# An attention decoder block on eight cores: the column sums move behind the V projection of the next head, into the bank of the K projection

## What was changed

The column sums of head h are issued at the end of iteration h, directly behind the V projection of head h+1, instead of behind the first two score tiles of head h+1. They are written to the second half of `k_ps`, so they wait until VectorE has made the low part of K (`k_split`) and no longer for the copy of V; the next K projection waits for the values that read them. The V projection no longer waits for those values. The column sums of the last two heads stay where they were.

```diff
         def colsum_bank(h):
 
 
-            return (vc_ps if h < LAST - 1 else k_ps if h < LAST else score_bank(LAST, 0))[:, OWN:2 * OWN]
+            return (k_ps if h < LAST else score_bank(LAST, 0))[:, OWN:2 * OWN]
...
             def column_sums(h):
                 if h < LAST - 1:
 
+                    pe.wait_ge(k_split, h + 2)
+                if h == LAST - 1:
                     wait(pe, val_ready, h)
-                    pe.wait_ge(v_copied, h + 2)
                 if h == LAST:
...
             def next_values(h):
 
                 pe.wait_ge(v_copied, h)
-                wait(pe, val_ready, min(h, LAST - 1) - 1)
                 project(V, h, v_ps, own).then_inc(v_proj, 1)
 
             for h in range(LAST):
                 scores(h, 0)
                 scores(h, 1)
-                if h > 0:
-                    column_sums(h - 1)
-
                 project(Q, h + 1, q_ps[:, :], slice(0, SQ)).then_inc(q_proj, 1)
                 scores(h, 2)
                 scores(h, 3)
+
+                wait(pe, val_ready, h)
                 project(K, h + 1, k_ps[:, :], slice(0, SQ)).then_inc(k_proj, 1)
                 if h > 0:
                     out_projection(h - 1)
                 if h + 1 < LAST:
                     next_values(h + 1)
+                    column_sums(h)
```

## The program it belongs to

```python
def _L0_attn_ref(x, w_qkv, w_o):           # 16 heads of 128, no mask
    qkv = jnp.einsum('bsh,hf->bsf', x, w_qkv).reshape(b, s, 3, N_HEADS, D_HEAD)
    q, k, v = (qkv[:, :, i].transpose(0, 2, 1, 3) for i in range(3))
    scores = jnp.einsum('bhqd,bhkd->bhqk', q, k) / jnp.sqrt(jnp.float32(D_HEAD))
    probs = jax.nn.softmax(scores, axis=-1)
    values = jnp.einsum('bhqk,bhkd->bhkd', probs, v)   # column sums of probs, times v
    values = values.transpose(0, 2, 1, 3).reshape(b, s, N_HEADS * D_HEAD)
    return jnp.einsum('bsf,fh->bsh', values, w_o)

x = x + _L0_attn_ref(_layernorm(x), w_qkv, w_o)        # x: (4, 512, 512)
x = x + _L0_xattn_ref(_layernorm(x), ctx, mask)        # 64 memory rows
x = x + _L0_ffn_ref(_layernorm(x), ...)                # 512x512 with 16 low-rank experts, top 2
```

## Baseline

| what | before |
|---|---|
| time, median of 3 runs | 224.85 us (224.65 to 225.19) |
| profiled execution: time, span of the slowest core | 225.54 us, 223.9 us |
| TensorE busy, share of the chain that ended last | 96%, 89% |
| VectorE, ScalarE, GpSimd busy | 64%, 54%, 61% |
| granted TensorE clock, cores 0 to 7 | 0.999 to 1.000 |
| longest listed waits of TensorE | 1.6 us for `xT` (L452), 1.4 us for `ones` (L513), 1.2 us in two for `norm_buf` (L435) |
| cadence of the column sums (L491) | 98.85 and 110.09 us: 11.24 us per head |

### One profiled run, no edit

How to read it: one execution, slowest core, us unless ns; L and a number is a source line. 1 busy time by engine, 2 the same in 40 slices (tenths; PEclk the granted TensorE clock), 3 DMA queues, 4 the chain that set the end, 5 groups by cost and what they waited for, 6 DMA issues and landing times.

```text
span 223.9 us, 4345 instructions; the slowest of 8 cores (222.5 to 223.9 us)
## 1 busy us (share of the span) xinstructions
PE 215.5 (96%) x1114; PEld 181.2 (81%) x1114; DVE 142.9 (64%) x324; ACT 121.6 (54%) x275; POOL 137.7 (61%) x146
## 2 busy tenths in 40 slices
PE   7599999999999999999999999999999999998995
PEld 6389888888888888888888888888888888676884
DVE  2475776575757665757884747474747477468473
ACT  2345776464646565656475656575656555155110
POOL 2426576767686979696978686868697924010500
PEclk9999999999999999999999999999999999999999
DMA  5944405784918060605050506050501010000002
GB/s 130 285 147 142 143 1 97 206 202 165 258 46 247 36 190 0 187 0 192 1 189 3 188 1 188 1 192 1 187 13 37 1 49 0 0 0 3 1 4 94
DMA packets 7609, 21.42 MB, mean 96 GB/s; under 512 B 1632, under 2 KB 2016, under 8 KB 7456
## 3 DMA queue, kind: packets, MB, share of 16 engines
q1 hardware_dynamic: 7296, 21.13, 31.6%
q10 hardware_dynamic: 288, 0.00, 0.1%
HBM read 20.61 MB, written 0.52 MB: 94 GB/s over the span
## 4 chain that ended last, share of the span: by engine, by line
PE 89%; DMA 3%; DVE 2%; ACT 2%; issue 1%; SPq 0%; POOL 0%; DVEq 0%; ACTq 0%; POOLq 0%
PE score_ps L458 19%; PE q_ps L429 6%; PE q_ps L430 6%; PE k_ps L430 6%; PE k_ps L429 6%; PE q_ps L431 6%; PE k_ps L431 6%; PE out_ps L429 3%; PE out_ps L430 3%; PE out_ps L431 3%; PE vc_ps L431 3%; PE vc_ps L430 3%; PE vc_ps L429 3%; DMA w_raw<-in_w_first 3%; PE k_ps L452 1%
## 5 line engine op out<-in xcount | busy, mean ns | idle before, releaser
L353 POOL TENSOR_TENSOR w_sp<-w_raw,w_sp 128x512 fp32r<-128x512 f32 x47 | 62.9, 1342 | 9.3 <-ACT w_sp L709 6.1
L886 DVE TENSOR_REDUCE negm<-score_ps 128x1 f32<-128x512 f32 x63 | 43.1, 690 | 33.8 <-PE score_ps L458 33.7
L743 ACT ACTIVATE E<-score_ps,negm 128x512 f32<-128x512 f32 x63 | 43.3, 691 | 25.6 <-DVE negm L886 25.4
L458 PE MATMUL score_ps<-qk 128*128 128x512 f32 x189 | 48.4, 391 | 0.0
L458 PEld LDWEIGHTS score_ps<-qk 128*128 128x128 f32 x189 | 34.4, 188 | 6.7 <-issue 0.2
L709 ACT ACTIVATE w_sp<-w_raw 128x512 fp32r<-128x512 f32 x48 | 30.0, 625 | 5.9 <-DMA w_raw<-in_w_first 5.9
L905 DVE SCALAR_TENSOR_TENSOR acc<-E,rz,acc 128x256 f32<-128x256 f32 x45 | 26.2, 582 | 8.2 <-DVE rz L893 8.2
L350 POOL TENSOR_TENSOR acc_sp<-acc,ones 128x256 fp32r<-128x256 f32 x15 | 9.2, 614 | 28.4 <-DVE acc L905 28.4
L429 PE MATMUL q_ps<-xT,w_sp 128*128 128x512 f32 x60 | 23.5, 392 | 0.0
L430 PE MATMUL q_ps<-xT,w_sp 128*128 128x512 f32 x60 | 23.5, 392 | 0.0
L431 PE MATMUL q_ps<-xT,w_sp 128*128 128x512 f32 x60 | 23.3, 389 | 0.0
(11 more groups left out here) (212 smaller groups left out, 422.4 us busy)
## 6 DMA issues: line engine op xcount, KB each, us to landing
w_raw<-in_wqkv SPq DMA_DIRECT2D x15, 768.0 KB, 5.8
wo_raw<-in_wo SPq DMA_DIRECT2D x16, 256.0 KB, 3.5
x_rows<-in_x SPq DMA_DIRECT2D x4, 256.0 KB, 5.1
W_raw<-in_WT SPq DMA_DIRECT2D x1, 1024.0 KB, 8.1
w_raw<-in_w_first SPq DMA_DIRECT2D x3, 256.0 KB, 7.6
xaw_raw<-in_xaw SPq DMA_DIRECT2D x1, 640.0 KB, 6.6
BT_raw<-in_BT SPq DMA_DIRECT2D x1, 512.0 KB, 5.8
bias_b<-in_bias SPq DMA_DIRECT2D x1, 256.0 KB, 4.7
```

Of the source, the lines that this page charges most:

```text
L353: return nc.gpsimd.tensor_tensor(dst, src, hi.bitcast(fp32), ALU.subtract)
L458: return nc.tensor.matmul(score_bank(h, t)[:, :], qk[:, h % 2, 0, fq, t * P:(t + 1) * P], qk[:, h % 2, 1, fk, :], start=start, stop=stop)
L743: nc.scalar.activation(E[:, h % 2, t], score_bank(h, t)[:, :], ACT.Exp, bias=negm[:, h % 2, t:t + 1], accum_out=zsum[:, h % 2, t:t + 1])\
L886: nc.vector.tensor_reduce(negm[:, h % 2, t:t + 1], score_bank(h, t)[:, :], AX.X, ALU.max, negate=True).then_inc(max_ready, 1)
```

## Measured

Run time went up by 0.55%.

| | before | after |
|---|---|---|
| time, median of 8 runs each | 224.94 us (224.65 to 225.59) | 226.33 us (225.42 to 226.88) |
| ratio after / before | | 1.0055, 95% interval 1.0036 to 1.0074 |
| profiled execution: time, span of the slowest core | 225.54 us, 223.9 us | 226.42 us, 224.8 us |
| median of the eight cores' spans | 223.0 us | 223.85 us |

The change made the kernel 0.55% slower, 1.24 us by the ratio (1.39 us between the medians); 225.95 us was predicted. In the later runs cores 4 to 7 had a mean granted clock of 0.97 to 0.99 in nearly every execution of every kernel, that of before too, so they are compared by the spans of those among cores 0 to 3 that had a mean clock of 0.998 or more.

What follows compares the result with a forecast made beforehand. The prediction took TensorE, busy for 96% of the span, to set the time from first head to last. One stop in head 0 added 1.1 us: 224.85 + 1.1 = 225.95 us, range 225.3 to 226.6.

Steps and rivals of the forecast that it cites:

- TensorE has no slack in the loop, so a delay in head 0 reaches the end: Loop over heads: TensorE, busy 96% of the span, has no later idle time, so head 1's scores' 1.1 us delay persists.
- The stop costs 0.84 + 0.19 + 0.05 = 1.1 us: Head 0: TensorE waits 0.84 us for GpSimd's low part, plus 0.19 exposed weight load and about 0.05 handover.
- A usual head has 0.79 us of room and loses nothing: Usual head: GpSimd's split ends at 96.67, the column sums' turn comes at 97.46, so nothing is lost.
- Head 3, with 0.22 us of room, loses 0.1 us at most: Head 3: the split ends at 63.52, the column sums' turn comes at 63.74; loss 0.1 us at most.
- No gain stands against it; the earlier Q projection is paid back: Loop: earlier column sums help nothing, as VectorE is occupied and TensorE does not wait for them; later scores offset earlier Q.
- The sum, 225.95 us: Whole kernel: 224.85 + 1.1 = 225.95 us; slower by over 0.2% was given 80%.
- The strongest counter-case of the prediction: Head 0's split ends earlier or tail slack absorbs the delay: time stays at 224.9 us; within 0.2% was given 15%.

## Looking back

### Why the time rose as predicted, and where the sum was off

**The main cause** is one stop of TensorE in the first iteration. Behind the V projection of head 1 the column sums of head 0 are due, but GpSimd ends the split of their operand (the low part that they read) 0.8 us later; iteration 0 has no output projection to fill the time. The timeline of the changed kernel shows the scores of head 1 starting 1.07 us late on the slowest core, and its list of waits has 0.8 us for `acc_sp` on all eight. With this head alone changed, cores at full clock took 1.03 us more than before (223.63 against 222.60 us); with this head alone undone they took no more than before (222.55 us). In every kernel in which the column sums of head 0 had to wait they started 0.14 to 0.15 us behind the end of that split on the cores at full clock, even where four filler matmuls stood in front of them. The share of busy time hides the stop: TensorE is at 96% in both.

**Point by point.**

- *TensorE has no slack in the loop, so a delay in head 0 reaches the end.* Right. The delay of iteration 0 was 1.13 us (11.00 against 9.87 us), and the loop became 1.0 to 1.2 us longer.
- *The stop costs 0.84 + 0.19 + 0.05 = 1.1 us.* Right in the sum. By the parts of core 1 the split was 29.55 - 28.73 = 0.82 us late, the weight load began 0.12 us after that, and about 0.13 us went by until the pace of before was reached (0.82 + 0.12 + 0.13 = 1.07). The handover was more than twice the estimate, the exposed weight load less. What that instruction loads is `ones`, which was ready long before; it stands behind the wait all the same. A second wait that the change adds, for the low part of K, had no term: it ended 0.22 us behind the turn (28.95 against 28.73) and was hidden by the longer one. The Trainium skill, "TensorE: Matmul & The Clock Gate", section "Step-by-step: what each phase is for", says that TensorE pulls weight loads ahead of matmuls in flight. The trace agrees where nothing waits (in iteration 6 the load of the column sums starts with the last V matmul, at 97.32), and in iteration 0 the load came only 0.12 us after the split had ended, at 29.67.
- *A usual head has 0.79 us of room and loses nothing.* Right: 0.79 us was left in iteration 6 of the changed kernel too.
- *Head 3, with 0.22 us of room, loses 0.1 us at most.* Too low for half of the cores. Iteration 3 took 11.24 us before and 11.32 to 11.33 on four cores, 11.47 to 11.48 on the other four, so up to 0.25 us. The column sums did not wait there: on core 1 the split ended at 63.31 and they started on time, at 63.53. But their weight load came 0.12 us behind the split, at 63.43, and not with the last V matmul, and behind them the first score matmul of the next head was 0.19 us late (0.03 on the other four cores) and the second another 0.07 (on all). With 0.44 us of room, in iteration 1, 0.03 us was lost, with 0.79 us nothing. Why the delay falls behind the column sums is not shown.
- *No gain stands against it; the earlier Q projection is paid back.* This step failed. It put the new place at no gain, and there was one. Before, the Q projection directly behind the column sums took 2.75 us, and behind score tiles it takes 2.72. An iteration without a delay took 11.22 us instead of 11.24, which over some ten iterations gives 0.2 us back. With one score tile left between V projection and column sums it was 11.21 us, and that kernel, with a wait of 0.35 us in head 0, ended within 0.1 us of before at full clock (222.67 against 222.60 us).
- *The sum, 225.95 us.* Head 3 and this gain nearly cancel, so at full clock the change costs 0.87 us by the spans and 1.0 to 1.2 by the loop, near the forecast. The median was 226.33 us, 0.4 us more. What the sum had no term for is the clock: in five of the eight executions of the changed kernel at least one core had a mean clock of 0.988 to 0.991 and a span of 224.5 to 225.0 us, against 223.1 to 224.2 on all others but one (225.2). In the profiled one the last part of the kernel ran at 0.81 on two cores and cost them 1.0 us. The three executions without such a core took 225.42, 225.88 and 226.88 us. So the sum was of the right size for the stop, and that the median came so close to it rests in part on luck: three terms that it put at nothing, the loss in iteration 3, the gain of pace and the clock, were small or of opposite sign. That the change brings the clock about is not shown in these executions: of those of before only one has its clocks recorded, and it had none of it. In later sessions, on cores whose clock was low with every kernel, it was lower by 0.005 with the new order, also with head 0 put back, and that kernel took about 0.5 us more than before (228.36 against 227.8 and 228.51 against 228.03 us) with no loss at full clock.

The strongest counter-case of the prediction, that the split ends earlier or that the tail absorbs the delay, did not come: the split still ended 0.8 us late, and from the last head's fourth score tile to the end the cores at full clock took 35.81 to 35.88 us, against 35.80 to 35.93 before.

### What to carry to other kernels

When an instruction moves forward in the order of an engine that never waits, look up the room that its operand has in every iteration, not in the usual one: here thirteen heads had 0.2 to 0.8 us, and the first, which lacks one stage of the pipeline, missed by 0.8 us and decided the outcome. Such an edge iteration can keep the old order, as the kernel with head 0 undone did at full clock (222.5 us, against 223.6 with the change and 222.6 to 222.7 before). A small room is not free either: 0.22 us of it still cost 0.1 to 0.25 us. A moved pair of matmuls also changes the pace of what now follows or no longer follows it, by 0.02 to 0.03 us each time.

### What the runs showed of the hardware

- Twelve matmuls of 512 columns took 2.75 us directly behind two of 256 columns and 2.72 us behind others of 512. In the trace of the kernel before, the starts of the first ones are 0.23 to 0.24 us apart, those of the last ones 0.22 to 0.23 us:

```profile
99.08 0.40 PE L429 MATMUL q_ps<-xT,w_sp 128*128 128x512 f32 x1
99.31 0.40 PE L430 MATMUL q_ps<-xT,w_sp 128*128 128x512 f32 x1
99.55 0.39 PE L431 MATMUL q_ps<-xT,w_sp 128*128 128x512 f32 x1
...
101.15 0.39 PE L429 MATMUL q_ps<-xT,w_sp 128*128 128x512 f32 x1
101.37 0.39 PE L430 MATMUL q_ps<-xT,w_sp 128*128 128x512 f32 x1
101.60 0.39 PE L431 MATMUL q_ps<-xT,w_sp 128*128 128x512 f32 x1
```

  Before, an iteration has two such changes from 256 to 512 columns (the scores behind the V projection take 1.39 us for six matmuls, those behind Q 1.36), after it has one. Why the pace drops there, no run isolates.
- TensorE's weight load for the column sums started 0.12 us behind the end of the split that it had to wait for, both when it was late (29.67 us against 29.55) and when it was 0.22 us early (63.43 against 63.31); the first matmul behind the late one came 0.15 us behind that end.
- The granted clock took a value between the two levels, 0.81, from about 212 us to the end on two cores of one die, while the other two cores of the same die stayed at 1.00 with the same work. In the later sessions it came in stretches of 3.7 to 6.3 us, the first at 25.9 to 27.5 us from the span's start and the last ended before 169 us, on cores 4 to 7 in the traces of all six runs, at nearly the same times within the pairs 4 and 5, 6 and 7. A mean clock of 0.992 on a single core was something else in the two traces that have it: a short stretch at 0.50, the lower of the two levels, about 10 us from the span's start, and no 0.81. The Trainium skill, "TensorE: Matmul & The Clock Gate", section "Seeing it yourself", tells of a peak-current limiter that takes the whole die to 13/16 once three of its cores run dense matmuls, and holds it while the load lasts. The value agrees (13/16 = 0.8125); the extent does not: in these traces it came to pairs of cores, late or in stretches, under a load that lasted on all eight.
